# Squares with the sum taken on ScalarE in the layer norm of a graph attention kernel

### What does this kernel compute?

```python
Wh = x @ W
We = entity_embs @ W
scores = (Wh @ a1)[:, None] + (We @ a2)[None, :]
e = where(scores > 0, scores, 0.2 * scores)
e = where(adj > 0, e, -9e15)
h = softmax(e, axis=1) @ entity_embs + x
z = x + elu(h)
out = (z - mean(z)) / sqrt(var(z) + 1e-5)      # over the 64 features
```

### What was edited?

It applies to groups 0 to 3. VectorE no longer subtracts the mean from the data: part 5 of `finish` only writes the negated mean, one column per tile. ScalarE squares tile by tile with that column as bias and writes each tile's sum of squares with the same instruction, in place of one pass over all tiles; part 6, which added up the squares on VectorE, keeps only its wait. A new part 9 multiplies the negated mean by the reciprocal root to an offset, and ScalarE's scaling, which is by tile before and after, takes that offset as its bias. The steps move: parts 6 and 7 from steps 24 and 25 to 26 and 27, part 9 to step 30, the scaling from step 30 to step 31. Group 4 keeps the old passes.

```diff
--- before.py
+++ after.py
@@ -52,9 +52,9 @@
 DROW_AT = 28
 FEATURES_AT = 11
 NONE_AT = (27, 29)
-RESCALE_AT = 30
+RESCALE_AT = 31
 NONE = 40
-FINISH_AT = {7: 0, 13: 1, 17: 2, 18: 3, 19: 4, 20: 5, 24: 6, 25: 7}
+FINISH_AT = {7: 0, 13: 1, 17: 2, 18: 3, 19: 4, 20: 5, 26: 6, 27: 7, 30: 9}
 ROWS = N // 512
 CODES_AT = 7
 HIST_FROM = 9
@@ -170,6 +170,8 @@
         total = sb("total", [P, T], fp32)
         mean = sb("mean", [P, T], fp32)
         var = sb("var", [P, T], fp32)
+        minus_mean = sb("minus_mean", [P, T], fp32)
+        offset = sb("offset", [P, T], fp32)
         rstd = sb("rstd", [P, T], fp32)
         mhalf = sb("mhalf", [P, T], fp32)
 
@@ -250,6 +252,7 @@
         var_done = sem("var_done")
         rstd_done = sem("rstd_done")
         centred = sem("centred")
+        offset_done = sem("offset_done")
         square_done = sem("square_done")
         y_done = sem("y_done")
         last_done = sem("last_done")
@@ -422,9 +425,9 @@
                 ins.then_inc(feats_taken, 1)
 
             def rescale(g):
-                act.wait_ge(rstd_done, g + 1)
+                act.wait_ge(offset_done, g + 1)
                 for t in range(SIZES[g]):
-                    ins = act.activation(y[:, t, :], y[:, t, :], ACT.Copy, scale=rstd[:, t:t + 1])
+                    ins = act.activation(y[:, t, :], y[:, t, :], ACT.Identity, bias=offset[:, t:t + 1], scale=rstd[:, t:t + 1])
                 ins.then_inc(y_done, 1)
 
             def none_rows(g, k):
@@ -438,9 +441,10 @@
                                bias=minus_one[:, :]).then_inc(none_done, 1)
 
             def squares(g):
-                n = SIZES[g]
                 act.wait_ge(centred, g + 1)
-                act.activation(e[:, 0:n, :], y[:, 0:n, :], ACT.Square).then_inc(square_done, 1)
+                for t in range(SIZES[g]):
+                    ins = act.activation(e[:, t, :], y[:, t, :], ACT.Square, bias=minus_mean[:, t:t + 1], accum_out=var[:, t:t + 1])
+                ins.then_inc(square_done, 1)
 
             def take_row(g):
                 act.wait_ge(row_mm, g + 1)
@@ -701,15 +705,23 @@
                 elif part == 4:
                     fin_wait()
                     fin_inc(dve.tensor_reduce(mean[:, 0:n], y_g, AX.X, ALU.add))
+                elif part == 5 and g + 1 < NG:
+                    fin_wait()
+                    dve.tensor_scalar(minus_mean[:, 0:n], mean[:, 0:n], -1.0 / F, None, ALU.mult).then_inc(centred, 1)
                 elif part == 5:
                     fin_wait()
                     dve.scalar_tensor_tensor(y_g, spread(mean), -1.0 / F, y_g, ALU.mult, ALU.add).then_inc(centred, 1)
+                elif part == 6 and g + 1 < NG:
+                    dve.wait_ge(square_done, g + 1)
                 elif part == 6:
                     dve.wait_ge(square_done, g + 1)
                     fin_inc(dve.tensor_reduce(var[:, 0:n], e_g, AX.X, ALU.add))
                 elif part == 7:
                     fin_wait()
                     dve.tensor_scalar(var[:, 0:n], var[:, 0:n], 1.0 / F, EPS, ALU.mult, ALU.add).then_inc(var_done, 1)
+                elif part == 9:
+                    dve.wait_ge(rstd_done, g + 1)
+                    dve.tensor_tensor(offset[:, 0:n], minus_mean[:, 0:n], rstd[:, 0:n], ALU.mult).then_inc(offset_done, 1)
                 else:
                     dve.wait_ge(centred, g + 1)
                     dve.wait_ge(rstd_done, g + 1)
```

### What does the profiler show before the change?

One profiled execution on the slowest core, in us unless ns is written; L12 is line 12 of the kernel. 1 busy time (PEld: TensorE's weight loads), 2 busy tenths in 40 slices (PEclk: granted clock), 3 DMA queues, 4 the chain that ended last, 5 costly groups with the idle time before them and its releaser, 6 DMA issues.

```text
span 302.2 us, 8288 instructions
## 1 busy us (share of the span) xinstructions
PE 266.6 (88%) x3510; PEld 138.2 (46%) x3510; DVE 251.8 (83%) x384; ACT 234.2 (78%) x349; POOL 45.1 (15%) x55
## 2 busy tenths in 40 slices
PE   2737999899899999989999999899999789998950
PEld 1224667566555545544444444344443335433520
DVE  2791699977978979787899998889999998999824
ACT  1433598897888797987998969989978798967950
POOL 8322222121121111211111110000003000001201
PEclk9965999999999999999999999999999999999995
DMA  6999999999999999999999900000000000000010
GB/s 171 184 103 103 104 105 105 105 105 105 106 105 105 105 105 106 103 117 106 105 103 105 98 7 26 2 2 4 0 2 2 0 37 2 0 3 2 0 37 26
DMA packets 35636, 20.48 MB, mean 68 GB/s; under 512 B 1872, under 2 KB 34960, under 8 KB 35472
## 3 DMA queue, kind: packets, MB, share of 16 engines
q0 software_dynamic: 33936, 16.78, 67.1%
q1 hardware_dynamic: 1664, 3.18, 3.2%
HBM read 69.24 MB, written 1.05 MB: 233 GB/s over the span
## 4 chain that ended last, share of the span: by engine, by line
PE 53%; issue 19%; DVE 10%; ACT 8%; DMA 6%; POOL 2%; POOLq 1%; DVEq 0%; ACTq 0%
PE acc L899 24%; PE acc L902 11%; PE pairs L848 8%; DMA raw<-adj_dram 6%; PE hist L864 4%; DVE xm L657 4%; ACT wts L407 4%; DVE wts L664 3%; ACT mask L394 1%; DVE ent_part L751 1%; POOL raw L335 1%; PE acc L827 1%; PE misc L876 1%; PE acc L914 1%; POOL rstd L344 1%
## 5 line engine op out<-in xcount | busy, mean ns | idle before, releaser
L664 DVE SCALAR_TENSOR_TENSOR wts<-pb,q_bend,xm 128x768 f32<-128x768 f32 (+2 forms) x160 | 167.3, 1068 | 19.8 <-PE acc L902 18.9
L407 ACT ACTIVATE wts<-wts,q_bias,unit 128x768 f32<-128x768 f32 (+2 forms) x160 | 165.6, 1071 | 21.5 <-DVE wts L664 20.6
L899 PE MATMUL acc<-wts,ent_sb 128*32 128x384 f32 (+2 forms) x1280 | 156.7, 512 | 7.5 <-ACT wsum_sb L459 4.2
L902 PE MATMUL acc<-wts,onesf 128*32 128x256 f32 (+1 forms) x1152 | 98.9, 355 | 0.0
L902 PEld LDWEIGHTS acc<-wts,onesf 128*32 128x32 f32 x1152 | 44.4, 110 | 67.4 <-issue 61.1
L899 PEld LDWEIGHTS acc<-wts,ent_sb 128*32 128x32 f32 x1280 | 42.8, 109 | 31.9 <-ACT wts L407 12.3
L394 ACT COPY mask<-pairs 128x384 int32<-128x384 int32 (+2 forms) x80 | 36.5, 501 | 23.8 <-PE pairs L848 23.6
L335 POOL DMA_DIRECT2D raw<-adj_dram x40 | 33.3, 835 | 129.0 <-PE pairs L848 128.2
L657 DVE TENSOR_TENSOR xm<-mask,drow 128x768 uint16<-128x768 uint16 (+2 forms) x80 | 46.3, 578 | 1.4 <-ACT drow L449 1.3
L848 PE MATMUL pairs<-ident,raw 128*128 128x128 bf16 x512 | 37.9, 227 | 8.1 <-DMA raw<-adj_dram 8.1
L848 PEld LDWEIGHTS pairs<-ident,raw 128*128 128x128 bf16 x512 | 30.3, 101 | 21.9 <-issue 12.3
(11 more groups left out here) (129 smaller groups left out, 127.2 us busy)
## 6 DMA issues: line engine op xcount, KB each, us to landing
raw<-adj_dram POOLq DMA_DIRECT2D x16, 512.0 KB, 35.3
raw<-adj_dram POOLq DMA_DIRECT2D x16, 384.0 KB, 24.2
raw<-adj_dram POOLq DMA_DIRECT2D x7, 256.0 KB, 15.5
ent_nat<-ent_blocks_dram SPq DMA_DIRECT2D x1, 1024.0 KB, 5.1
x_sb<-x_dram SPq DMA_DIRECT2D x2, 256.0 KB, 9.0
out_dram<-y SPq DMA_DIRECT2D x2, 256.0 KB, 2.0
x_sb<-x_dram SPq DMA_DIRECT2D x2, 192.0 KB, 9.0
out_dram<-y SPq DMA_DIRECT2D x2, 192.0 KB, 1.9
```

The source lines that it names most:

```text
L407: act.activation(part, part, ACT.Exp, bias=q_bias[:, b:b + 1], scale=unit[:, :]).then_inc(w_done, 1)
L664: dve.scalar_tensor_tensor(wts[:, i % SLOTS, 0:n], pb[:, P * TILE0[g]:P * TILE0[g] + n], q_bend[:, b:b + 1], half_of(xm[:, i // 2 % (XS // ...
L899: pe.matmul(acc[0][to:to + Q, 0:n], ent_sb[:, b, Q * f:Q * f + Q], part[:, n * k:n * k + n], start=(b == 0), stop=(b == NB - 1))
L902: ins = pe.matmul(acc[1][Q * k:Q * k + Q, 0:P * m], onesf[:, 0:Q], part[:, P * t:P * t + P * m], start=(b == 0), stop=(b == NB - 1))
```

### What were the times without the change?

| | |
|---|---|
| median of 3 runs | 306.16 us (304.44 to 306.54) |
| profiled execution | 304.23 us, span 302.2 us |
| TensorE busy (matmul) | 266.6 us, 88% of the span |
| VectorE busy | 251.8 us, 83% |
| ScalarE busy | 234.2 us, 78% |
| GpSimd busy | 45.1 us, 15% |
| chain that ended last | PE 53%, issue 19%, DVE 10%, ACT 8%, DMA 6%, POOL 2% |

### What was predicted before the run?

TensorE was taken to bound up to about 200 us, VectorE to lead to 258 us, VectorE and ScalarE nearly level after. A 0.5 to 1 us gain against nothing to 1 us lost in the last group summed to about zero: 306.0 us (303.4 to 309.6).

### Faster or slower?

The kernel needs nearly the same time, 0.4% more.

The changed kernel takes 306.07 us (median of 20 runs, 304.73 to 307.77), the kernel before 304.69 us beside it (304.20 to 306.54): ratio 1.004, 95% interval 1.0022 to 1.0059. It is slower by 0.4%. Split at 306 us, 15 of the 20 runs before and 10 of the 20 after lie in the lower part, so the medians compare different mixtures: the lower parts' medians are 0.9 us apart (304.62 and 305.51 us), and so are the upper parts' (306.18 and 307.11 us).

A forecast was written before the change was run, and what follows sets the result against it.

The forecast's parts named there:

- VectorE loses 0.77 us a group, 3.1 us in all: VectorE, per finished group: loses centring (548 ns) and squares' reduction (542 ns), gains two passes priced like 161 ns.
- In the stretch that VectorE bounds this gains 0.5 to 1 us: From 200 to 258 us, where VectorE is busy 55.34 of 58 us: 0.5 to 1 us gained.
- Eight squares by tile take 2 us if the sum is free, 3 to 4 us if it needs a second step: ScalarE's squares over eight tiles: 2.00 or 3 to 4 us for 0.61; five weight buffers should cover most.
- The way to slower that the prediction named: Sum output over 0.4 us per tile, weight buffers empty at four groups, about 310 us; slower by over 1%: 0.20.
- ScalarE scales by tile before and after; moving that delays only the last exponential: ScalarE's scaling at a group's end: the move delays only the last step's exponential; no size given.
- The first two groups are slack: Up to about 200 us TensorE is dense, 66.28 of 68 us; VectorE's saving in the first two groups is slack.
- The offset's wait for the reciprocal root is covered: At each group's finish, the offset's wait for the reciprocal root should be covered by two steps.

### Why the prediction failed by a term it left out

The prediction said no change (306.0 us against 306.16 then measured for the kernel before). The kernel became 0.4% slower (ratio 1.004, 1.0022 to 1.0059). That the measured 306.07 us lies next to the predicted 306.0 us is luck: 306.16 us was the median of three runs (304.44, 306.16 and 306.54 us), and twenty runs of the kernel before gave a median of 304.69 us. The main cause is the bias of the scaling. A scaling that reads an offset column beside the scale column takes 430 ns a tile instead of 336 ns, and eight tiles take 2.75 us instead of 2.00 us on ScalarE. At the ends of the last two groups ScalarE works without a gap, so both times nearly the whole 0.75 us reach the end. The kernel before with nothing but such a bias, of zeros, took 1.0069 times as long (1.0048 to 1.0090); the changed kernel with the bias taken out (and the mean left in the output) took 0.9999 times as long (0.9972 to 1.0025). The bias came with another function, Identity for Copy, and no run separates the two; but a square with one column takes 336 ns, as the copy with one column does, so the function hardly sets the price.

Point by point:

- *VectorE loses 0.77 us a group, 3.1 us in all.* Right: its busy time fell by 3.2 us.
- *In the stretch that VectorE bounds this gains 0.5 to 1 us.* The mechanism was right: with the bias taken out, the kernel gained 1.1 us over the stretch in which group 2 is finished, a little more than forecast. With the bias 0.7 us of it went at the end of the same group.
- *Eight squares by tile take 2 us if the sum is free, 3 to 4 us if it needs a second step.* It needs one: 2.65 us, between the two guesses. The weight buffers did not cover it at once (TensorE was busy for only 1.78 of 4 us behind the squares in the last group), but the time was made up before the group ended. Without the bias the last group cost nothing, squares and all, and spreading the squares over steps left the last group's loss of 0.7 us as it was. The way to slower that the prediction named, a sum output above 0.4 us a tile and some 310 us, did not come: a square with its sum comes every 0.33 us.
- *ScalarE scales by tile before and after; moving that delays only the last exponential.* This is the step that failed. The sum priced the passes that changed their form and took the scaling at its old price, since its count and its shape stayed; one operand more in the same instruction was not priced. It is 0.7 us at each of two group ends, 1.4 us, in a sum held to be zero. The move itself costs nothing: back at step 30 the ratio was 1.0053 (1.0025 to 1.0080), no better.
- *The first two groups are slack.* Wrong for group 0: TensorE waits there for masks that ScalarE copies behind the squares, and 0.7 us stay lost, with the bias or without; with the squares spread over steps they are not lost. Right for group 1.
- *The offset's wait for the reciprocal root is covered.* Not for group 0, where VectorE waits 3.8 us for GpSimd, once; the other groups show no such wait. It is off the path: three steps on, a kernel with the change is no later than it was behind the squares.

The wait for masks at group 0's squares shows in the changed kernel's groups of TensorE from 108 to 113 us (busy us, mean ns, then the idle time before and what ended it), which had no idle time in the kernel before. It makes up 0.4 of the 0.7 us:

```profile
L876 PE MATMUL hist<-mask,codes 128*32 128x512 fp8e3 x16 | 1.4, 387 | 0.4 <-ACT mask L397 0.4
```

The sum, as the traces of the variants give it to the end of the last exponential: 0.7 lost at group 0's squares, 1.1 gained while group 2 is finished, 0.7 and 0.7 lost to the bias: 1.0 us later. The medians differ by 1.4 us, and the ratio's interval is 0.7 to 1.8 us (times 304.69), so the sum lies within it, and close to the 0.9 us between the two kernels' medians over their runs below 306 us, and over those above. A trace gives one execution only, though: in the changed kernel's own profile 1.6 us more were lost in the last group, where the granted clock fell to half and averaged 0.58 from 278 to 282 us. The same idle TensorE had no such fall with the scaling at step 30, with the change on group 3 alone, and with the bias taken out. How often it falls in the changed kernel's runs, and so how much of the median is due to it, stays open.

For the price of the operand the Trainium skill has a rule: "ScalarE: Activation LUTs", section "What ACT_TABLE_LOAD costs", says that each pointer operand of one column adds about 93 ns to an ACTIVATE. The traces agree, with 94 ns (336 to 430).

### What carries over to other kernels?

Folding a subtraction into the bias of a pass that exists anyway is not free where the pass is short: on 64 elements a tile the extra column made the instruction 28% longer. Price every instruction that the change edits, also those whose count and shape stay, and look at which engine works without a gap where each of them sits; there the difference passes whole to the end, while a burst in mid-group may be made up. When two traces differ early by chance, measure from a landmark behind that.

### What did the runs show of the hardware?

- A pass of ScalarE over 64 elements takes 336 ns with a scale column, 430 ns with scale and bias columns, and eight in a row take 2.00 and 2.75 us.
- A sum output on ScalarE is a second instruction of 190 ns in the records. Back to back, a square with its read comes every 0.33 us, as often as a scaling with two columns (2.65 us and 2.75 us for eight).
- After the same idle time of TensorE (2.22 us of 4) the granted clock fell from the level of 2.4 GHz to that of 1.2 GHz in one execution and stayed up in three others.
